# Local attention: rectified root seed, clamp in the first refining step, factor 8 in the query tables, negated maxima

**Trace summary.** The page is one execution under the profiler, slowest core; times in us unless marked ns, Lnnn a source line. Parts: engine busy times, 40 slices in busy tenths (PEclk is TensorE's granted clock), DMA queues, the critical chain, the costliest instruction groups (busy, mean ns, idle before and its releaser), DMA issues. The chain is left out here.

```text
span 5521.9 us, 77266 instructions
## 1 busy us (share of the span) xinstructions
PE 4022.7 (73%) x25236; PEld 2563.8 (46%) x25236; DVE 3786.7 (69%) x7355; ACT 2632.8 (48%) x6895; POOL 2173.7 (39%) x1599
## 2 busy tenths in 40 slices
PE   4399698698698798798868759666666665876666
PEld 2166366366366466466343433333333333544443
DVE  5698498497597597597263653799999998322323
ACT  2188388388387487486222211333333333353433
POOL 0276276276275375374121200366666665000000
PEclk7699799899899899899677779655555555677777
DMA  0011011011011011111000000000000000000000
GB/s 16 28 43 42 29 40 43 30 41 43 29 42 40 32 42 37 35 42 35 10 1 9 1 23 0 1 1 1 1 1 1 1 1 1 7 13 5 5 5 8
DMA packets 47608, 108.18 MB, mean 20 GB/s; under 512 B 8832, under 2 KB 8960, under 8 KB 45696
## 3 DMA queue, kind: packets, MB, share of 16 engines
q1 hardware_dynamic: 47232, 103.41, 6.2%
HBM read 29.98 MB, written 1.05 MB: 6 GB/s over the span
## 5 line engine op out<-in xcount | busy, mean ns | idle before, releaser
L873 POOL TENSOR_TENSOR slabs<-slabs 128x512 f32<-128x512 f32 x768 | 975.9, 1299 | 522.8 <-DVE slabs L807 522.8
L1639 DVE MAX8 slabs<-slabs 128x8 f32<-128x512 f32 x1084 | 691.6, 679 | 58.0 <-ACT slabs L1576 58.0
L606 PE MATMUL psum<-slabs 128*128 128x512 f32 x768 | 407.8, 657 | 272.1 <-DVE slabs L807 160.1
L1665 POOL TENSOR_SCALAR slabs<-slabs 128x512 f32<-128x512 f32 x256 | 399.7, 1561 | 471.6 <-DVE slabs L1645 471.6
L749 ACT ACTIVATE slabs<-slabs 128x96 f32<-128x96 f32 x1536 | 551.7, 360 | 42.6 <-PE psum L650 42.4
L1560 ACT ACTIVATE slabs<-slabs 128x512 f32<-128x512 f32 x316 | 211.8, 720 | 728.2 <-DVE slabs L1645 728.2
L862 POOL TENSOR_TENSOR slabs<-slabs 128x768 f32<-128x768 f32 x192 | 344.9, 1796 | 535.3 <-DVE slabs L784 534.7
L1498 PE MATMUL psum<-constants,slabs 128*128 128x128 f32 x1264 | 301.9, 402 | 301.0 <-POOL slabs L1668 300.0
L1641 DVE MATCH_REPLACE8 slabs<-slabs 128x512 f32<-128x512 f32 x768 | 513.0, 675 | 0.0
L1489 PE MATMUL psum<-slabs 8*128 8x512 f32 (+1 forms) x632 | 346.6, 1089 | 164.3 <-ACT slabs L1576 164.2
L642 PEld LDWEIGHTS psum<-weights,slabs 128*128 128x128 f32 x3072 | 372.2, 192 | 100.6 <-issue 86.1
(11 more groups left out here) (358 smaller groups left out, 8508.3 us busy)
## 6 DMA issues: line engine op xcount, KB each, us to landing
slabs<-slabs SPq DMA_DIRECT2D x192, 192.0 KB, 2.5
slabs<-slabs SPq DMA_DIRECT2D x192, 128.0 KB, 2.5
slabs<-F SPq DMA_DIRECT2D x6, 2756.5 KB, 10.3
slabs<-slabs SPq DMA_DIRECT2D x144, 64.0 KB, 2.1
weights<-S SPq DMA_DIRECT2D x4, 645.0 KB, 3.8
weights<-M SPq DMA_DIRECT2D x1, 2184.0 KB, 9.1
weights<-R SPq DMA_DIRECT2D x2, 1079.5 KB, 5.1
slabs<-x SPq DMA_DIRECT2D x1, 1024.0 KB, 4.9
```

Source lines behind the costliest of these rows:

```text
L606: last = nc.tensor.matmul(ps[:, i, :], tokens, w(name, 512 * half, 512), start=True, stop=True)
L873: nc.gpsimd.tensor_tensor(out[:, at, :], normed[:, at, :], table, ALU.mult).then_inc(rope_done, 1)
L1639: nc.vector.max(eight, work[side] if k else scores[slot + side]).then_inc(picked[b], 1)
L1665: nc.gpsimd.tensor_scalar(kept[n % 2], scores[slot], tops[:, slot, TOPK - 1:TOPK], None, ALU.is_ge).then_inc(kept_ready, 1)
```

**Timings so far.**

| What | Value |
|---|---|
| Median of 3 runs | 5544.11 us (5533.84 to 5544.77) |
| Profiled execution, its time | 5523.66 us |
| Its span | 5521.9 us |
| TensorE busy | 4022.7 us (73%) |
| VectorE busy | 3786.7 us (69%) |
| ScalarE busy | 2632.8 us (48%) |
| GpSimd busy | 2173.7 us (39%) |
| Mean granted TensorE clock | 0.792 of full speed |

**Task.**

```python
QK_SCALE = 8.0
l2norm = lambda t: t / jnp.maximum(jnp.linalg.norm(t, axis=-1, keepdims=True), 1e-12)
q = l2norm(q) * qs
k = l2norm(k) * ksc
q = q * cos * scale + rotate_half(q) * sin * scale
k = k * cos * inv + rotate_half(k) * sin * inv
sim = jnp.einsum('bhwie,bhwje->bhwij', bq, bk2) * QK_SCALE
sim = jnp.where(mask, -jnp.finfo(sim.dtype).max, sim)
attn = jax.nn.softmax(sim, -1)
```

**Change tried.** The separate clamp of the sums at 1e-24 goes from VectorE. ScalarE forms a rectified difference of the lifted sum and the lifted floor, then takes the logarithm of that plus the floor, so that the seed of the root is clamped as before; the clamp of the sum itself is done inside the first refining step. The factor 8 of the scores is put into the query tables on the host, so the exponential needs no scale, and the maximum is written with its sign turned instead of being multiplied by -8 in a second instruction.

```diff
-    ROOT_STEPS, MAX_STEPS = 5, 2
-    LIFT = 2.0 ** 20
+    ROOT_STEPS, MAX_STEPS = 4, 2
...
             def root_of_sum(u):
-                act.wait_ge(root_step, ROOT_STEPS * u + 2)
-                nc.scalar.activation(logs, sums, ACT.Ln, scale=LIFT).then_inc(logged, 1)
-                act.wait_ge(logged, u + 1)
+                act.wait_ge(root_step, ROOT_STEPS * u + 1)
+                nc.scalar.activation(logs, sums, ACT.Relu, scale=LIFT, bias=m.tiny[:, 2:3]).then_inc(logged, 1)
+                act.wait_ge(logged, 2 * u + 1)
+                nc.scalar.activation(logs, logs, ACT.Ln, bias=m.tiny[:, 3:4]).then_inc(logged, 1)
+                act.wait_ge(logged, 2 * u + 2)
                 nc.scalar.activation(root, logs, ACT.Exp, scale=-0.5).then_inc(rooted, 1)
...
             def exponential(u):
-                act.wait_ge(shift_ready, u + 1)
+                act.wait_ge(masked_step, MAX_STEPS * u + 2)
...
-                    last = nc.scalar.activation(probs[:, n, :], masked[:, n, :], ACT.Exp, bias=shifts[:, n:n + 1], scale=8.0,
+                    last = nc.scalar.activation(probs[:, n, :], masked[:, n, :], ACT.Exp, bias=shifts[:, n:n + 1],
                                                 accum_out=denom[:, n:n + 1])
...
             def sum_squares(u):
-                step = Chain(dve, root_step, ROOT_STEPS * u)
                 dve.wait_ge(squared, u + 1)
-                step(nc.vector.tensor_reduce(sums, squares, axis=AX.X, op=ALU.add))
-                nc.vector.tensor_scalar(sums, sums, 1e-24, None, ALU.max).then_inc(root_step, 1)
+                nc.vector.tensor_reduce(sums, squares, axis=AX.X, op=ALU.add).then_inc(root_step, 1)
 
             def normalise(u):
-                step = Chain(dve, root_step, ROOT_STEPS * u + 2)
+                step = Chain(dve, root_step, ROOT_STEPS * u + 1)
                 dve.wait_ge(rooted, u + 1)
-                step(nc.vector.tensor_tensor(grown, root, sums, ALU.mult))
+                step(nc.vector.scalar_tensor_tensor(out=grown, in0=sums, scalar=LEAST, in1=root, op0=ALU.max, op1=ALU.mult))
...
                 dve.wait_ge(masked_step, MAX_STEPS * u + 1)
-                nc.vector.tensor_reduce(tops, masked, axis=AX.X, op=ALU.max).then_inc(masked_step, 1)
-                dve.wait_ge(masked_step, MAX_STEPS * u + 2)
-                nc.vector.tensor_scalar(shifts, tops, -8.0, None, ALU.mult).then_inc(shift_ready, 1)
+                nc.vector.tensor_reduce(shifts, masked, axis=AX.X, op=ALU.max, negate=True).then_inc(masked_step, 1)
...
+    tiny[:, 2], tiny[:, 3] = -LIFT * LEAST, LIFT * LEAST
...
-    kinds = np.stack([a.astype(f) for a in (cos * scale, sin * scale, cos * inv, sin * inv)], 1)
+    kinds = np.stack([a.astype(f) for a in (QK_SCALE * cos * scale, QK_SCALE * sin * scale, cos * inv, sin * inv)], 1)
```

More of the change, by code:

```diff
@@ L475 @@
 UNITS = 2 * (TOK // P)
+LIFT, LEAST = 2.0 ** 20, 1e-24
+QK_SCALE = 8.0
 GROUPED = 2 * PAIRS
@@ L550, in windowed_attention @@
     logs, grown, root = (small[:, 16 + 16 * i:32 + 16 * i] for i in range(3))
-    tops, denom, inverse, shifts = (small[:, 80 + 8 * i:88 + 8 * i] for i in range(4))
+    denom, inverse, shifts = (small[:, 80 + 8 * i:88 + 8 * i] for i in range(3))
     v = [m.slab(16 + n // 2)[0:KEYS, 1024 * (n % 2):1024 * (n % 2) + 1024].rearrange("p (k d) -> p k d", k=2) for n in range(4)]
@@ L575, in windowed_attention @@
                    "squared logged rooted kT_copied qT_copied v_copied exp_done pT_copied context_copied "
-                   "root_step unit_normed k_roped q_roped masked_step shift_ready inverted resid_done "
+                   "root_step unit_normed k_roped q_roped masked_step inverted resid_done "
                    "rope_done probs_ready padded moved0 moved1 moved2 moved3") as (
@@ L579, in windowed_attention @@
             squared, logged, rooted, kT_copied, qT_copied, v_copied, exp_done, pT_copied, context_copied,
-            root_step, unit_normed, k_roped, q_roped, masked_step, shift_ready, inverted, resid_done,
+            root_step, unit_normed, k_roped, q_roped, masked_step, inverted, resid_done,
             rope_done, probs_ready, padded, *moved):
```

**Predicted.** VectorE was taken to close the local attention loop, with TensorE the next limit. Saving 0.5 us a unit over 192 units is 96 us: 5544 - 96 = 5448 us; predicted 5450 us, 5395 to 5520 in 8 of 10 cases.

**After the run.** Run time stayed within half a per cent, down by 0.21%.

The changed kernel took 5530.66 us (median of 10 runs, 5525.74 to 5535.20) where the kernel before took 5544.37 us (10 runs): a ratio of 0.9979, 95% interval 0.9970 to 0.9989. That is 13.7 us, one seventh of the 96 us in the sum. The two profiled executions are single ones and stand the other way round (spans 5532.5 us for the changed kernel, 5521.9 us before), so they are read by stages.

What follows compares the result with a forecast made beforehand.

Steps and rivals of the forecast that it cites:

- the 96 us in the sum: Local attention, all layers: 0.5 us saved a unit over 192 units, taken off 5544 us.
- VectorE's two instructions come off each unit: VectorE in local attention: clamp (1248 ns) and factor on the maxima (678 ns) go, together 1.93 us a unit.
- this shortens the unit: Local attention unit of about 9.57 us: shorter by at most about 0.8 us, taken as 0.5 us.
- VectorE closes the loop: Steady local attention: VectorE, busy 37.98 of 40 us, makes TensorE wait 17.2 us and ScalarE 24.8 us.
- TensorE's wait of 0.75 us a unit for the unit norm: TensorE's projection of the next unit waits 17.2 us in 220 us for VectorE's unit-norm product; this was the winnable time.
- The prize: Local attention: at most about 0.8 us a unit to win, of which 0.5 us was taken.
- TensorE's load as the next limit: After the change TensorE limits local attention: 36.66 of 40 us busy, 8.77 us a unit.
- The 9.57 us that the prediction counted for a unit: Local attention before the change: 23 units in 220 us, about 9.57 us each.
- 37.98 of 40 us: VectorE's busy time in steady local attention before the change, taken as nearly full and closing the loop.
- some 1.5 us of the two removed instructions were such waits: VectorE's clamp and factor: some 1.5 us of their 1.93 us are waits, probably for GpSimd; part may pass on.
- the strongest way to lose time: Refining steps wait behind GpSimd, rectifier added: unit 0.1 us longer, about 5563 us; slower by over 0.2% had chance 0.07.
- ScalarE could bear the rectifier: ScalarE gains a 216 ns rectifier, mostly loses its 1.08 us wait a unit, and ends under TensorE's load.

**Why the prediction was wrong.**

- **That VectorE's two instructions come off each unit was right, and that this shortens the unit was the step that failed.** The prediction said that VectorE closes the loop, that TensorE's wait of 0.75 us a unit for the unit norm would mostly vanish, and took 0.5 us a unit, 96 us, for its 5450 us. The clamp of the sums and the factor on the maxima (1.93 us a unit) did go and VectorE's busy time fell from 37.98 to 32.36 of 40 us. TensorE still waited for the unit norm, 17.5 us in 220 where it had waited 17.2, and the kernel gained 13.7 us (ratio 0.9979, 0.9970 to 0.9989).

- **The main cause: in both kernels GpSimd's five multiplications set the length of a unit.** The unit norm is followed by the reciprocal that stands behind it in VectorE's queue, that releases GpSimd's scaling of the probabilities (1.8 us), then come four rotary multiplications (5.0 to 5.5 us), and only behind the end of the fourth is the next unit norm reached. In the changed kernel one unit is 1.80 us from the unit norm to GpSimd's start (0.30 of it a wait for ScalarE's exponentials), 7.19 us of GpSimd and 0.49 us of refining steps, 9.48 us. With two of the four rotary multiplications left out the changed kernel took 5390.1 us (0.9734 of the kernel before) and the kernel before 5388.5 us (0.9722): they drop by some 140 and 154 us, to the same time. The removed instructions lay inside a wait that ended with GpSimd anyway, so their time turned into longer waits for GpSimd and into idle time.

- **The prize was sized well, and the way to it was wrong.** The prediction took TensorE's load as the next limit and at most 0.8 us a unit as the gain. With half of the rotary multiplications the kernel before came from 9.37 to 8.52 us a unit, with TensorE busy 39.25 of 40 us. The 9.57 us that the prediction counted for a unit (23 in 220 us) are 9.37 by the distance of the unit norms (290.4 us over 31), and TensorE's load of 8.77 us is then about 8.6.

- **The loop is closed twice.** The first refining step reads two operands in SBUF and was seen to end with GpSimd's running multiplication: 1.24 us for 16 columns, where the same kind of step takes 0.17 us. In the changed kernel this is so in every other unit; in the others, and in most units of the kernel before, the rotary addition queued in front of it, also with two operands in SBUF, is held in the same way (1.24 to 1.83 us, where 0.65 are enough). And the unit norm is written over the one buffer that the multiplications read. A second buffer alone gained nothing that can be seen (5526.4 us, 0.9974, against 0.9979 for the change alone). Without the refining steps the changed kernel took 5477.8 us (0.9889) and in every other unit its unit norm then waited for the buffer; this gain is no larger than the steps' own 0.5 us a unit could give. Without the steps and with the second buffer it took 5387.2 us (0.9725), with TensorE busy 39.22 of 40 us. The Trainium skill, page "SBUF — State Buffer", section "Who interferes with whom", says that a VectorE instruction with two inputs in SBUF contends with a GpSimd instruction that reads SBUF. The trace agrees: 1.24 us against 0.17 us for the step, while the unit norm, with one input in PSUM, keeps its length where it runs beside the fourth multiplication (1.21 us, in the kernel with two buffers and no refining steps).

- **The busy time was misread.** 37.98 of 40 us looked like a full VectorE, but most of the clamp's 1248 ns on 16 columns and part of the rotary additions were waits for GpSimd counted as busy: with half of the rotary multiplications left out, the clamp of the kernel before took 174 ns and a rotary addition 693 where it had taken 937. The prediction saw that some 1.5 us of the two removed instructions were such waits, and did not ask until when they last. It named waits behind GpSimd as the strongest way to lose time; they did grow, by 0.31 us in the first refining step and 0.14 us in each rotary addition, though the kernel became no slower.

- **That ScalarE could bear the rectifier was right.** The rectifier took 302 ns and the logarithm 307 ns where 216 had been assumed, yet with the rectifier taken out again the kernel took 5528.9 us (0.9980), no different from the change with it (0.9979).

- **What the 13.7 us are.** From the first to the last unit norm of a layer the changed kernel's profile shows 287.1 to 289.0 us, against 290.3 to 290.5 us before. The six layers add up to 15.1 us less. Which of the three parts of the change brought it was not tried.

**What to carry to other kernels.**

Before an engine's busy time is taken for work, look for instructions of equal size whose durations differ several times over: what they wait for may be the pacer, and removing one of them only lets the next wait longer. Follow the loop from one instance of the gating instruction to the next and add the pieces up; a change that takes nothing out of that sum gains next to nothing (13.7 us here), even if another engine looks full. Where two gates stand one behind the other, opening one alone may gain nothing that can be seen, as the second buffer did here.

**What the hardware showed unexpectedly.**

A VectorE step held by GpSimd waits for the instruction that runs, not for the whole row of them: in the changed kernel a rotary addition that started at 1656.57 us, while the third of four multiplications ran, took 1.74 us and got through ahead of the fourth. The fourth took 1.71 us where the others take about 1.26, and the four took 5.41 us where they took 4.95 us in the unit before, in which no rotary addition got between. So GpSimd lost 0.46 us to it, inside the loop that sets the unit.

ScalarE's logarithm on 16 columns took 307 ns with its bias read from SBUF and 216 ns without; the rectifier, which reads its bias there too, took 302 ns. The Trainium skill, page "ScalarE: Activation LUTs", section "What ACT_TABLE_LOAD costs", gives about 93 ns for such a pointer operand; the trace agrees within a few ns (91 for the logarithm).
